# Second mixture of experts: gate weights on the input of W3, W2 of nine experts summed in one PSUM bank, W1 and W3 in three rotating banks

**Profile.** How to read it: one execution, slowest core, us unless ns; L and a number is a source line. 1 busy time by engine, 2 the same in 40 slices (tenths; PEclk the granted TensorE clock), 3 DMA queues, 4 the chain that set the end, 5 groups by cost and what they waited for, 6 DMA issues and landing times.

```text
span 3458.9 us, 46208 instructions
## 1 busy us (share of the span) xinstructions
PE 2689.4 (78%) x18736; PEld 1538.6 (44%) x18736; DVE 1814.4 (52%) x2770; ACT 1882.0 (54%) x1765; POOL 3.6 (0%) x12
## 2 busy tenths in 40 slices
PE   8999898777987779876798677986789867897115
PEld 4766355343553435534355343553435534453002
DVE  5464755535555355553555446554455544574434
ACT  2443335764357643576435764467534576446994
POOL 0000000000000000000000000000000000000000
PEclk8997989658896588966888668986678866798557
DMA  3000000000000000000000000000000000000000
GB/s 123 1 1 1 20 1 1 1 1 7 1 1 1 1 7 1 1 1 1 7 2 1 1 1 7 1 1 1 1 4 1 1 1 1 4 1 1 0 0 6
DMA packets 4559, 18.66 MB, mean 5 GB/s; under 512 B 608, under 2 KB 864, under 8 KB 3808
## 3 DMA queue, kind: packets, MB, share of 16 engines
q1 hardware_dynamic: 4320, 15.38, 1.2%
HBM read 13.28 MB, written 2.10 MB: 4 GB/s over the span
## 4 chain that ended last, share of the span: by engine, by line
PE 52%; ACT 23%; DVE 12%; issue 12%; DVEq 0%; DMA 0%; ACTq 0%; SPq 0%
ACT back_cosines L1316 8%; ACT back_cosines L1318 4%; PE one_ps L1705 4%; PE one_ps L858 2%; PE two_ps L1271 2%; PE two_ps L906 2%; PE one_ps L833 2%; PE two_ps L553 2%; PE one_ps L839 2%; PE one_ps L762 2%; PE two_ps L997 1%; PE two_ps L858 1%; ACT front_scratch L929 1%; PE one_ps L768 1%; ACT L1853 1%
## 5 line engine op out<-in xcount | busy, mean ns | idle before, releaser
L1316 ACT ACTIVATE back_cosines<-back_cosines 128x4096 f32<-128x4096 f32 x128 | 458.1, 3611 | 0.5
L929 ACT ACTIVATE front_scratch<-one_ps 128x1152 f32<-128x1152 f32 x168 | 171.7, 1022 | 267.1 <-PE one_ps L844 267.0
L1326 DVE TENSOR_REDUCE back_nsum<-back_cosines 128x8 f32<-128x2048 f32 x64 | 143.2, 2281 | 247.5 <-ACT back_cosines L1316 247.4
L793 DVE TENSOR_REDUCE front_negm<-one_ps 128x8 f32<-128x1024 f32 (+1 forms) x168 | 204.5, 1221 | 63.3 <-PE one_ps L768 62.2
L1318 ACT ACTIVATE back_cosines<-back_cosines,wts 128x4096 f32<-128x4096 f32 x64 | 236.2, 3702 | 1.2 <-DVE back_cosines L1389 0.7
L833 PE MATMUL one_ps<-ident_bf,mask_q 128*128 128x256 bf16 x480 | 95.7, 308 | 92.1 <-ACT front_scratch L929 80.6
L1271 PE MATMUL two_ps<-back_cosines,back_vs 128*18 128x256 f32 x896 | 98.1, 592 | 84.0 <-DVE back_vs L1338 84.0
L1705 PE MATMUL one_ps<-front_xn,wts 128*128 128x512 f32 x252 | 140.2, 684 | 28.8 <-DVE front_scratch L1736 28.5
L762 PE MATMUL one_ps<-front_qkr 32*128 32x128 f32 (+1 forms) x896 | 138.7, 419 | 19.0 <-issue 14.5
L1389 DVE TENSOR_SCALAR back_cosines<-two_ps 128x2048 f32<-128x2048 f32 x56 | 128.3, 2290 | 36.7 <-PE two_ps L1253 36.6
L692 ACT ACTIVATE back_cosines<-two_ps,wts 128x512 fp32r<-128x512 f32 x28 | 19.3, 688 | 229.7 <-PE two_ps L906 229.7
(11 more groups left out here) (624 smaller groups left out, 5860.3 us busy)
## 6 DMA issues: line engine op xcount, KB each, us to landing
wts<-w_dram SPq DMA_DIRECT2D x1, 4184.0 KB, 15.1
front_xin<-x_dram SPq DMA_DIRECT2D x8, 256.0 KB, 4.2
out_dram<-back_z SPq DMA_DIRECT2D x8, 256.0 KB, 2.0
wts<-w_dram SPq DMA_DIRECT2D x1, 1736.5 KB, 19.0
wts<-w_dram SPq DMA_DIRECT2D x1, 1199.0 KB, 5.4
wts<-w_dram SPq DMA_DIRECT2D x1, 1152.0 KB, 17.0
wts<-w_dram SPq DMA_DIRECT2D x3, 256.0 KB, 5.7
wts<-w_dram SPq DMA_DIRECT2D x1, 516.5 KB, 4.5
```

What stands on the lines that cost most here:

```text
L793: nc.vector.tensor_reduce(into, h.ps[:, js, :].rearrange("p j (g k) -> p j g k", k=keys), AX.X, ALU.max, negate=True).then_inc(h.max_done. ...
L929: nc.scalar.activation(h.probs[:, e % 2, 0:n * HEADW].rearrange("p (k c) -> p k c", c=HEADW), h.ps[:, 0:n, 0:HEADW], ACT.Exp, scale=float( ...
L1316: nc.scalar.activation(cosines, cosines, func, scale=scale).then_inc(h.arc_pass.sem, 1)
```

**Starting point.**

| what | value |
| --- | --- |
| median of 3 runs (lowest to highest) | 3453.61 us (3449.62 to 3460.66) |
| the profiled execution's own time | 3460.64 us |
| its span | 3458.9 us |
| granted TensorE clock, mean over the span | 0.783 |
| TensorE matmul busy | 2689.4 us (78%) |
| ScalarE busy | 1882.0 us (54%) |
| VectorE busy | 1814.4 us (52%) |
| chain that ended last, by engine | PE 52%, ACT 23%, DVE 12%, issue 12% |

**Task.**

```python
def _swiglu(x, w1, w2, w3):
    return jax.nn.silu(x @ w1.T) * (x @ w3.T) @ w2.T
...
combine = jnp.sum(jax.nn.one_hot(topi, NUM_EXPERTS, dtype=xf.dtype) * topw[..., None], axis=1)
shared = _swiglu(xf, sW1, sW2, sW3)
h = jax.nn.silu(jnp.einsum('td,efd->etf', xf, eW1)) * jnp.einsum('td,efd->etf', xf, eW3)
eo = jnp.einsum('etf,edf->etd', h, eW2)
specialist = jnp.einsum('te,etd->td', combine, eo)
moe_out = (shared + specialist).reshape(B, S, d)
return X + moe_out
```

**Modification.** W3 is linear, so the gate weight of an expert may stand on its input: VectorE multiplies `xn` by the gate weights into a second half of `hid` (new, two products ahead), and W3 reads that. The results of W2 need no weight then, and all nine are accumulated by TensorE in bank 3; one addition to `z` is left at the end. W1 and W3 write banks 0, 1, 2 in turn, each matmul with its own signal and step, and W1 of an expert no longer waits for the product of the expert just before it, but for that of the one before that. All nine run-length tables (three engines, each with fronts, loop and backs) are replaced by new ones.

```diff
-        self.hid_ps = signal("hid_ps", {..., "moe1": EXPERTS + 1, ...})
+        self.hid_ps = signal("hid_ps", {..., "moe1": 2 * (EXPERTS + 1), ...})
+        self.xw_ready = signal("xw_ready", {"moe1": EXPERTS})
...
         def moe1_pe(pe, h, turn, s):
             for e in range(EXPERTS + 2):
                 yield
-                if e == 0:
+                if e <= EXPERTS:
                     yield
-                    pe.wait_ge(h.wbc_ready.sem, h.wbc_ready.at(turn, s, 2))
-                else:
+                    if e == 0:
+                        pe.wait_ge(h.wbc_ready.sem, h.wbc_ready.at(turn, s, 2))
+                    elif e > 1:
+                        pe.wait_ge(h.hid_ready.sem, h.hid_ready.at(turn, s, e - 1))
+                    nc.tensor.matmul(h.ps[:, 2 * e % 3, :], W(s, "w1")[:, e * P:(e + 1) * P], h.xn[:], start=True, stop=True)\
+                        .then_inc(h.hid_ps.sem, 1)
+                    yield
+                    if e > 0:
+                        pe.wait_ge(h.gate_ready.sem, h.gate_ready.at(turn, s, e))
+                    if e < EXPERTS:
+                        pe.wait_ge(h.xw_ready.sem, h.xw_ready.at(turn, s, e + 1))
+                    nc.tensor.matmul(h.ps[:, (2 * e + 1) % 3, :], W(s, "w3")[:, e * P:(e + 1) * P],
+                                     h.hid[:, e % 2, 1, :] if e < EXPERTS else h.xn[:], start=True, stop=True)\
+                        .then_inc(h.hid_ps.sem, 1)
+                if e > 0:
+                    yield
                     pe.wait_ge(h.hid_ready.sem, h.hid_ready.at(turn, s, e))
-                if e <= EXPERTS:
-                    for i, w in enumerate(("w1", "w3")):
-                        last = nc.tensor.matmul(h.ps[:, i, :], W(s, w)[:, e * P:(e + 1) * P], h.xn[:], start=True, stop=True)
-                    last.then_inc(h.hid_ps.sem, 1)
-                if e > 0:
-                    if e >= 3:
-                        yield
-                        pe.wait_ge(h.ffn_taken.sem, h.ffn_taken.at(turn, s, e - 2))
-                    nc.tensor.matmul(h.ps[:, 2 + (e - 1) % 2, :], W(s, "w2")[:, (e - 1) * P:e * P],
-                                     h.hid[:, (e - 1) % 2, 0, :], start=True, stop=True).then_inc(h.ffn_ps.sem, 1)
+                    nc.tensor.matmul(h.ps[:, 3, :], W(s, "w2")[:, (e - 1) * P:e * P], h.hid[:, (e - 1) % 2, 0, :],
+                                     start=(e == 1), stop=(e == EXPERTS + 1), skip_group_check=True).then_inc(h.ffn_ps.sem, 1)
...
+        def moe1_weighted_dve(dve, h, turn, s, e):
+            nc.vector.tensor_tensor(h.hid[:, e % 2, 1, :], h.xn[:], h.wbc[:, e, :], ALU.mult).then_inc(h.xw_ready.sem, 1)
...
         def moe1_dve(dve, h, turn, s):
-            for e in range(EXPERTS + 2):
...
-                    nc.vector.tensor_tensor(h.hid[:, e % 2, 0, :], h.gate[:, e % 2, :], h.ps[:, 1, :], ALU.mult)\
-                        .then_inc(h.hid_ready.sem, 1)
...
-                        nc.vector.tensor_tensor(h.tmp, h.ps[:, 2 + f % 2, :], h.wbc[:, f, :], ALU.mult)\
-                            .then_inc(h.ffn_taken.sem, 1)
...
-                    nc.vector.tensor_tensor(h.z[:], h.z[:], h.tmp, ALU.add).then_inc(h.ffn_added.sem, 1)
+            dve.wait_ge(h.wbc_ready.sem, h.wbc_ready.at(turn, s, 2))
+            for e in range(2):
+                moe1_weighted_dve(dve, h, turn, s, e)
+            for e in range(EXPERTS + 1):
+                yield
+                yield
+                dve.wait_ge(h.gate_ready.sem, h.gate_ready.at(turn, s, e + 1))
+                dve.wait_ge(h.hid_ps.sem, h.hid_ps.at(turn, s, 2 * e + 2))
+                if e >= 2:
+                    dve.wait_ge(h.ffn_ps.sem, h.ffn_ps.at(turn, s, e - 1))
+                nc.vector.tensor_tensor(h.hid[:, e % 2, 0, :], h.gate[:, e % 2, :], h.ps[:, (2 * e + 1) % 3, :], ALU.mult)\
+                    .then_inc(h.hid_ready.sem, 1)
+                if e + 2 < EXPERTS:
+                    moe1_weighted_dve(dve, h, turn, s, e + 2)
+            yield
+            dve.wait_ge(h.ffn_ps.sem, h.ffn_ps.at(turn, s, EXPERTS + 1))
+            nc.vector.tensor_tensor(h.z[:], h.z[:], h.ps[:, 3, :], ALU.add).then_inc(h.ffn_added.sem, 1)
```

More of the change, by code:

```diff
@@ L448, in __init__ @@
         self.wbc_ready = signal("wbc_ready", {"moe0": 2, "moe1": 2, "mlp": 1})
-        self.hid_ps = signal("hid_ps", {"moe0": EXPERTS, "moe1": EXPERTS + 1, "mlp": CH0})
+        self.hid_ps = signal("hid_ps", {"moe0": EXPERTS, "moe1": 2 * (EXPERTS + 1), "mlp": CH0})
         self.gate_ready = signal("gate_ready", {"moe1": EXPERTS + 1})
@@ L452, in __init__ @@
         self.ffn_ps = signal("ffn_ps", {"moe0": EXPERTS + 1, "moe1": EXPERTS + 1, "mlp": 1})
-        self.ffn_taken = signal("ffn_taken", {"moe0": 2, "moe1": EXPERTS + 1, "mlp": 1})
-        self.ffn_added = signal("ffn_added", {"moe1": EXPERTS + 1, "mlp": 1})
+        self.xw_ready = signal("xw_ready", {"moe1": EXPERTS})
+        self.ffn_taken = signal("ffn_taken", {"moe0": 2, "mlp": 1})
+        self.ffn_added = signal("ffn_added", {"moe1": 1, "mlp": 1})
         self.arc_raw = signal("arc_raw", {"arccos": 2})
@@ L1719, in moe1_act @@
                 table(None)
-                act.wait_ge(h.hid_ps.sem, h.hid_ps.at(turn, s, e + 1))
+                act.wait_ge(h.hid_ps.sem, h.hid_ps.at(turn, s, 2 * e + 1))
                 if e >= 2:
                     act.wait_ge(h.hid_ready.sem, h.hid_ready.at(turn, s, e - 1))
-                nc.scalar.activation(h.gate[:, e % 2, :], h.ps[:, 0, :], ACT.Silu).then_inc(h.gate_ready.sem, 1)
+                nc.scalar.activation(h.gate[:, e % 2, :], h.ps[:, 2 * e % 3, :], ACT.Silu).then_inc(h.gate_ready.sem, 1)
@@ L1752, in moe1_dve @@
             yield
-            dve.wait_ge(h.ffn_added.sem, h.ffn_added.at(turn, s, EXPERTS + 1))
+            dve.wait_ge(h.ffn_ps.sem, h.ffn_ps.at(turn, s, EXPERTS + 1))
+            nc.vector.tensor_tensor(h.z[:], h.z[:], h.ps[:, 3, :], ALU.add).then_inc(h.ffn_added.sem, 1)
+            yield
+            dve.wait_ge(h.ffn_added.sem, h.ffn_added.at(turn, s))
             into = handed[0] if h is one_front and turn.register is None else handed[1]
```

**Effect.** Run time went down by 1.3%.

The changed kernel took 3410.25 us (median of 4 runs, 3400.31 to 3420.05), the kernel before 3452.38 us (median of 4 runs). The ratio is 0.9871, with a 95% interval of 0.9847 to 0.9894: 44.5 us less (3452.38 x 0.0129), between 37 and 53 us.

The account below looks back on a forecast made before the run. It took the expert chain through three engines as the bound, becoming bound by TensorE. Six loop passes at 6.5 us give 39 us, the fronts about 7 us, together 46 us less: 3407 us, between 3380 and 3436 us.

Parts of the forecast that it names:

- The experts are a chain through three engines: In the mixture, TensorE, silu and product run in turn, 3.39 us per expert; TensorE-bound instead, about 0.7 us less each.
- The three rotating banks do this: In the mixture, W1 of the next expert runs during silu and product of this one, giving about 0.7 us per expert.
- VectorE's nine operations fewer are off the path: In each mixture, VectorE falls from 27 operations to 18, off the path except in the tail.
- The exception that the prediction made: In the mixture's tail, VectorE loses one operation that lies on the path, 0.7 us.
- The mixture ends a loop pass: At the end of each loop pass, `handed` ends the front; at most about 9 to 10 us, 6.5 us taken.
- The discount: In the loop pass, blocks still break into the expert chain, so 6.5 us is taken of about 9 to 10 us.
- The fronts give 7 us: Mixture running alone at the start: seven experts and the tail, 0.7 us each, and a little more, about 7 us.
- Nothing else moves: Whole kernel: the 46 us sum holds only the loop passes, 39 us, and the fronts, about 7 us.
- The rival: Loop: new run lengths make expert and block matmuls block each other, 3 us longer per pass, 3472 us; slower: chance 0.05.
- the term for the loop: Six loop passes at 6.5 us each give 39 us.

**Why the prediction was right.**

The main cause of the measured 44.5 us: the chain of each expert through TensorE, ScalarE and VectorE was opened at two places (silu starts after W1 alone, and W1 no longer waits for the product of the expert just before), so that TensorE itself became its bound. One expert alone went from 3.39 us to 2.57 us, which is its three matmuls back to back at 0.86 us. With both openings closed again and everything else of the change kept, it was 3.39 us again and the kernel took 3467.06 us, 0.54% more than before. The loop passes show the same: from VectorE's copy of the gate weights, with which the experts can begin, to the start of the next pass it took 50.9 us before, 50.1 us with both openings closed, and 42.6 us with both open.

- *The experts are a chain through three engines, about 0.7 us of which can be hidden for each expert, and then TensorE is the bound.* Right; the size was 0.82 us, since the matmuls need 2.57 us and not the 2.7 us read from one W1-to-W2 distance.
- *The three rotating banks do this, because W1 of the next expert runs while silu and product are made.* Only half of it. The prediction passed over the other half, that silu now starts after W1 and runs beside W3. Taking the early W1 back left 2.82 us per expert, making silu wait for W3 left 2.57 us, and only both together gave 3.39 us. Either opening is nearly enough where the mixture runs alone. In the loop, each taken back costs 1.8 to 2.1 us per pass, and both 7.5 us. The early silu needs neither the third bank nor the rest of the change: put alone into the kernel before, it gave 2.82 us per expert, 3.3 to 3.4 of the 8.3 us per loop pass, and ratios of 0.9865 and 0.9896 in two timings. The traces show how these can be about the ratio of the whole change (0.9871): against the changed kernel the two of this kernel, which has the old order of steps everywhere, are 42 and 18 us longer in the loop, but 8 and 11 us shorter in the fronts and 11 us shorter in the backs.
- *VectorE's nine operations fewer are off the path.* Right as long as the chain is closed: with 18 operations an expert then took 3.39 us, the same as with 27, and the whole rest of the change gave 0.8 us per loop pass. The exception that the prediction made, 0.7 us less in the tail, is about that and measured 0.94 us: from the last product to `handed` it took 3.57 us before and 2.63 us in the changed kernel (the rows stand behind this list). Once silu is early, the step falls short: with the same 2.82 us per expert alone, a loop pass with 27 operations and the old order took 47.5 us to the next pass, and one with 18 operations, the sum on TensorE and the new order 44.4 us. Which of the three gives this was not taken apart.
- *The mixture ends a loop pass, and at most 9 to 10 us can be had there; 6.5 us was taken.* The limit was right and the share of it was set too low: from the copy of the gate weights to the next pass it takes 42.6 us in place of 50.9 us, 8.3 us less. With 1.0 us outside that stretch this makes 9.3 us per pass and 56.0 us in six, where 39 us was forecast. The discount was for the blocks, which would break into the chain. They do, but it is they that are pushed back: their last write came 34.8 us after the copy of the gate weights and now comes 39.6 us after it, 1.4 us after `handed`, so little is lost by it.
- *The fronts give 7 us.* Too high: 4.4 us in the trace. The second mixture there became 7.2 us shorter (38.4 to 31.2 us), but began 2.8 us later.
- *Nothing else moves (unsaid: the sum has no other term).* This was the step missed. The new run-length tables also reorder the last two backs, in which this mixture does not run, and they took 487.8 us in place of 478.4 us. With the old tables put back there alone they took 480.5 us. Why the new order costs this is open: ScalarE loads its function table seven more times there (9.0 us), but hardly more of these loads lie on the chain that ended last. The traced 56.0 + 4.4 - 9.4 us make the 51.1 us between the spans (within 0.1 us). That the sum, 46 us, came near was luck in part: the term for the loop was 17 us too small, the one for the fronts 2.6 us too large, and the loss of 9.4 us in the backs was not seen.
- *The rival, matmuls of experts and blocks that hold each other up with the new order, 3 us per pass.* It did not happen in the loop, where a pass became 9.3 us shorter. A cost of the new order did appear in the backs.

The tail of the mixture in a loop pass, from VectorE's last product to `handed` (VectorE's timeline), in the kernel before and in the changed one:

```profile
1254.17 0.69 DVE L1736 TENSOR_TENSOR front_scratch<-front_scratch,one_ps 128x512 f32<-128x512 f32 x1 [1.46 <-ACT front_scratch L1723]
...
1257.74 0.69 DVE L1757 TENSOR_TENSOR handed<-front_x,front_z 128x512 f32<-128x512 f32 x1
```

```profile
1234.28 0.69 DVE L1751 TENSOR_TENSOR front_scratch<-front_scratch,one_ps 128x512 f32<-128x512 f32 x1 [1.39 <-ACT front_scratch L1732]
...
1236.91 0.69 DVE L1763 TENSOR_TENSOR handed<-front_x,front_z 128x512 f32<-128x512 f32 x1
```

What stays open: whether the new order also costs time in the fronts. Their end lay at 395.8 to 405.9 us in the two traces of identical fronts of the changed kernel, which is as wide as the difference in question. The traces speak for a cost, though: the second mixture there began 350.8 to 361.8 us after the start in the three with the old order (the kernel before, and twice with the separate signals alone), at a mean granted clock of 0.90 to 0.94 up to then, and 364.6 to 374.7 us after it in the five with the new order, at 0.85 to 0.90. Whether the order lowers the clock or chance did is not shown; the fronts with the old tables and the new steps were not tried.

**What to carry to other kernels.**

Where several matmuls share one signal, ask which of them the next engine needs: a signal per matmul lets the activation of the first run beside the second, and that alone took an expert from 3.39 to 2.82 us here, and a loop pass from 50.9 to 47.5 us. Write the chain of one turn as a sum of rows, and compare it with the busy time of its longest engine: once a wait is opened, more buffers give only what is left between the two (2.82 to 2.57 us where the chain ran alone). Where other work shares the engines, check it in that stretch too: in the loop the rest of the change still gave 5 us per pass (47.5 to 42.6 us). When a change brings new tables for the whole program, cut both traces at the same writes and look at the stretches in which nothing should differ.

**What the runs showed of the hardware.**

TensorE's clock can stay at its lower level while the engine has work all the time. The changed kernel and the one with only the backs in the old order run the same program in the fronts, yet the last write of the fronts into `handed` came at 395.81 us in one and at 405.86 us in the other. Busy time by stretch, with the granted clock after the POOL column, of the changed kernel and then of the other:

```profile
60.00:80.00 20.00, 19.30 (x213) 12.02 (x207) 10.85 (x15) 6.96 (x8) 0.00 (x0) 0.87 0.00 1
```

```profile
60.00:80.00 20.00, 20.00 (x137) 11.23 (x137) 7.22 (x7) 4.66 (x5) 0.00 (x0) 0.50 0.00 1
```

With TensorE busy for 20.00 of 20 us the clock was 0.50 throughout, the 1.2 GHz level, and only 137 matmul records were done where the other execution did 213 at a mean of 0.87. The Trainium skill, "TensorE: Matmul & The Clock Gate", Part 1, says that the throttled state is the default and that activity releases it; the first row does not contradict that, the second does not agree with it, for it shows 20 us of activity without release (the clock rose after that: 0.57 from 80 to 90 us, 1.00 from 90 to 100 us, with TensorE as busy as before). The same VectorE operation (the first of L1552) then starts at 116.91 us in one execution and at 128.31 us in the other, and 10.05 us of this are left when the loop begins.

Silu (0.60 us) reads one PSUM bank while W3 writes another, and neither takes longer for it: silu took 0.60 us in the kernel before too, after W3, and W3 shows 1.02 us with silu beside it (first two rows, the changed kernel) and without (third row, both waits put back, where silu starts at 389.46).

```profile
381.77 1.02 PE L1714 MATMUL two_ps<-front_scratch,wts 128*128 128x512 f32 x2
381.97 0.60 ACT L1732 ACTIVATE front_scratch<-two_ps 128x512 f32<-128x512 f32 x1 [1.98 <-PE two_ps L1707]
```

```profile
388.40 1.02 PE L1714 MATMUL two_ps<-front_scratch,wts 128*128 128x512 f32 x2
```

The Trainium skill, "PSUM — Partial Sum Buffer", summary of rules, asks for a different bank when PSUM is read during a matmul; these kernels do so, and the rows add that it cost neither side time here.
